# Expert tiles in alternating sizes, sixteen bf16 weight chunks, projection units in parts, and rows scattered to a region per expert

## The diff under test

The units are no longer pinned to steps: every K, Q, V and W unit is cut in four parts of two (V: four) matmuls, and the parts are spread evenly over the steps of a query block. Sums and values of a query block are copied out of PSUM by VectorE before the logarithm and the product (sums_out, values_out), and units wait for that copy. The output projection, transposes and logits of the last pair begin earlier. The top-two choice and the ranks are worked out per four token tiles (A and M in the TAIL); a token's row goes to region e of xs, at e x 2048 plus its rank, so a scatter needs no count of the other experts. xs grows from 5888 to 16384 rows and is cleared in eight transfers paced by n. The rows of a tile are gathered by number, an indirect DMA on GpSimd's queue. 16 instead of 12 chunks of each expert are staged, spread over 552 steps instead of one every second step; RG goes from 18 to 16. The tiles run in the order large, large, small, large, small, and so on. The rest of the routing arithmetic, the weight indices, and the final stage stay, with a table of row numbers (xidx) added.

```diff
-UNITS_AT = {
-    (0, 4): [("K", 0)],
-    (1, 4): [("K", 1)], (1, 6): [("K", 2)], (1, 8): [("K", 3)], (1, 10): [("K", 4)], (1, 12): [("K", 5)],
-    (2, 4): [("K", 6)], (2, 5): [("R", 0)], (2, 6): [("K", 7)], (2, 7): [("R", 1)], (2, 8): [("Q", 0)], (2, 9): [("R", 2)],
-    (2, 10): [("Q", 1)], (2, 11): [("R", 3)], (2, 12): [("Q", 2)], (2, 13): [("R", 4)], (2, 14): [("Q", 3)], (2, 15): [("R", 5)],
-    (2, 16): [("V", 0)], (2, 17): [("R", 6)], (2, 18): [("R", 7)], (2, 19): [("V", 1)], (2, 21): [("V", 2)],
-    (3, 4): [("R", 8)], (3, 5): [("V", 3)], (3, 6): [("R", 9)], (3, 8): [("R", 10)], (3, 9): [("V", 4)], (3, 10): [("R", 11)],
-    (3, 13): [("V", 5)], (3, 14): [("B", 0)], (3, 17): [("V", 6)], (3, 21): [("V", 7)],
-}
-LN_STEPS = {1: (7, 9, 11, 13), 2: (8, 12, 16, 20), 3: (8, 12, 16, 20)}
-WO_STEPS = {1: (4, 5, 6, 7, 8, 9, 10, 11), 2: (4, 6, 8, 10, 12, 14, 16, 18), 3: (4, 6, 8, 10, 12, 14, 16, 18)}
-
-TR_STEPS = {5: 0, 7: 1, 9: 2, 11: 3, 13: 4, 15: 5, 17: 6, 19: 7}
-LG_STEPS = {9: 0, 13: 1, 17: 2, 20: 3}
-
-TAIL = [("W", 0, 24), ("T", 0, 16), ("W", 0, 25), ("T", 0, 17), ("W", 0, 26), ("W", 0, 27), ("L", 0, 8), ("T", 0, 18), ("N", 0, 12),
-        ("T", 0, 19), ("W", 0, 28), ("W", 0, 29), ("L", 0, 9), ("T", 0, 20), ("N", 0, 13), ("T", 0, 21), ("W", 0, 30), ("W", 0, 31),
-        ("L", 0, 10), ("T", 0, 22), ("N", 0, 14), ("T", 0, 23), ("T", 0, 24), ("L", 0, 11), ("T", 0, 25), ("N", 0, 15)] + [
-            ("T", 0, 26), ("L", 0, 12), ("T", 0, 27), ("T", 0, 28), ("L", 0, 13), ("T", 0, 29), ("T", 0, 30), ("L", 0, 14), ("T", 0, 31), ("L", 0, 15)]
-
-
-def units_at(j, s, k):
-
-    if j < NPAIR - 1:
-        return [(u, j + 1, 8 * (j % 2) + i if u == "V" else i) for u, i in UNITS_AT.get((s, k), [])
-                if u != "V" or j < NPAIR - 2]
+PAIR_UNITS = ["K0", "K1 K2 R0 K3 R1 K4 R2", "K5 R3 K6 R4 K7 R5 Q0 R6 Q1 R7 Q2 R8 Q3 R9",
+              "V0 R10 V1 R11 V2 V3 V4 B0 V5 V6 V7"]
+LAST_TILES = [[], [0, 1], [2, 3, 4, 5], [6, 7, 8, 9, 10, 11]]
+
+PARTS = {"K": 4, "Q": 4, "V": 4, "W": 4}
+
+
+def tile_units(tt):
+
+    out = [("W", 0, 2 * tt), ("T", 0, 2 * (tt - 2)), ("W", 0, 2 * tt + 1), ("T", 0, 2 * (tt - 2) + 1), ("L", 0, tt - 3)]
...
+            out.append((w[0], j + 1, 8 * (j % 2) + int(w[1:]) if w[0] == "V" else int(w[1:])))
     return out
+
+
+def plan():
+
+    at = [[] for _ in range(NPAIR * NST)]
+    for j in range(NPAIR):
+        for s in range(4):
+            parts = [(u, q) for u in slot_units(j, s) for q in range(PARTS.get(u[0], 1))]
+            steps = list(range(3 if j < NPAIR - 1 else 5, S0[s + 1] - S0[s]))
+            for x, p in enumerate(parts):
+                at[j * NST + S0[s] + steps[x * len(steps) // len(parts)]].append(p)
+    return at
...
-TILES = [(512 * i, 512) for i in range(NBIG)] + [(512 * NBIG + 256 * i, 256) for i in range(NSML)]
+
+ORDER = [0] + [t for i in range(NSML) for t in (i + 1, NBIG + i)]
+TILES = [(512 * t, 512) if t < NBIG else (512 * NBIG + 256 * (t - NBIG), 256) for t in ORDER]
...
-RG = 18
+RG = 16
...
-STG = [hc for hc in range(HC) if hc % 11 not in (1, 3, 5, 7, 9)]
+STG = [hc for hc in range(HC) if hc not in (1, 5, 9, 13, 16, 20)]
...
-    xs = nc.dram_tensor("xs", [SLOTS, D], BF16, kind="Internal").ap()
+    xs = nc.dram_tensor("xs", [E * TOK, D], BF16, kind="Internal").ap()
...
             if kind == "K" or kind == "Q":
 
                 hw = i if kind == "K" else 2 * i
                 c0 = D if kind == "K" else 0
-                e.wait_ge(l_wqk[j % 2], 16 * (j // 2 + 1))
-                e.wait_ge(l_x[hw], 16)
-                for dc in range(8):
+                if q == 0:
+                    e.wait_ge(l_wqk[j % 2], 16 * (j // 2 + 1))
+                    e.wait_ge(l_x[hw], 16)
+                for dc in range(2 * q, 2 * q + 2):
...
+            elif kind == "M":
+
+                if i == 0:
+                    e.wait_ge(l_tri, 16)
+                e.wait_ge(v_m, i + 1)
+                e.matmul(o[:, 0:32], trib[:, 0:128], mbf[:, i * 32:i * 32 + 32], start=True, stop=True)
+                m = e.matmul(o[:, 32:64], trib[:, 128:256], mbf[:, i * 32:i * 32 + 32], start=True, stop=True)
...
         def denominator(slot):
 
-            e.wait_ge(p_pv, slot // 4 * NST + S0[slot % 4 + 1])
-            if slot >= 1:
-                e.wait_ge(a_rl, slot)
-            e.activation(lnS[0:64, :], pa[slot % 2][64:128, 0:512], AF.Ln).then_inc(a_lnl, 1)
-            e.activation(lnS[64:128, :], pa[slot % 2][0:64, 512:1024], AF.Ln).then_inc(a_lnl, 1)
-            e.wait_ge(a_lnl, 2 * slot + 2)
-            if slot >= 1:
-                e.wait_ge(v_y, 2 * slot)
-            e.activation(rden[:, :], lnS[:, :], AF.Exp, scale=-1.0).then_inc(a_rl, 1)
+            e.wait_ge(v_den, 2 * (slot + 1))
+            e.activation(den[:, :], den[:, :], AF.Ln).then_inc(a_lnl, 1)
+            e.wait_ge(a_lnl, slot + 1)
+            e.activation(den[:, :], den[:, :], AF.Exp, scale=-1.0).then_inc(a_rl, 1)
...
+        def sums_out(slot):
+
+            e.wait_ge(p_pv, slot // 4 * NST + S0[slot % 4 + 1])
+            e.tensor_copy(den[0:64, :], pa[slot % 2][64:128, 0:512]).then_inc(v_den, 1)
+            e.tensor_copy(den[64:128, :], pa[slot % 2][0:64, 512:1024]).then_inc(v_den, 1)
+
+        def values_out(slot):
+            e.tensor_copy(num[0:64, :], pa[slot % 2][0:64, 0:512]).then_inc(v_num, 1)
+            e.tensor_copy(num[64:128, :], pa[slot % 2][64:128, 512:1024]).then_inc(v_num, 1)
+
         def weighted(slot):
             j, s = slot // 4, slot % 4
             e.wait_ge(a_rl, slot + 1)
-            for hh in range(2):
-                e.tensor_tensor(y_sb[hh * 64:(hh + 1) * 64, j * TOK + s * 512:j * TOK + (s + 1) * 512],
-                                pa[slot % 2][hh * 64:(hh + 1) * 64, hh * 512:(hh + 1) * 512],
-                                rden[hh * 64:(hh + 1) * 64, :], ALU.mult).then_inc(v_y, 1)
+            e.wait_ge(v_num, 2 * (slot + 1))
+            e.tensor_tensor(y_sb[:, j * TOK + s * 512:j * TOK + (s + 1) * 512], num[:, :], den[:, :], ALU.mult).then_inc(v_y, 1)
...
+        def top_two(g):
+
+            def over4(a):
...
+            e.wait_ge(v_u1, UNO[("L", 0, 4 * g + 3)] + 1)
+            step(e.tensor_reduce(c[0], t3(lg), axis=AX.X, op=ALU.max))
+            e.tensor_tensor(t3(sh), t3(lg), over4(c[0]), ALU.subtract).then_inc(v_lg, 1)
+            e.wait_ge(a_ue, g + 1)
+            step(e.tensor_reduce(c[0], t3(u), axis=AX.X, op=ALU.max))
...
+            e.tensor_tensor(mbf[:, a], mk1, mk2, ALU.add).then_inc(v_m, 1)
...
+                for t in range(4):
+                    e.tensor_tensor(rank[:, (4 * i + t) * E:(4 * i + t + 1) * E], o[:, t * E:(t + 1) * E], cnt, ALU.add)
+                    m = e.tensor_tensor(cnt, cnt, o[:, 32 + t * E:32 + (t + 1) * E], ALU.add)
+                    if t < 3:
+                        step(m)
+                m.then_inc(v_u1, 1)
+                e.wait_ge(v_u1, u + 1)
+                a = slice(32 * i, 32 * i + 32)
+                step(e.scalar_tensor_tensor(t3(rw[7][:, a]), iota.unsqueeze(1).to_broadcast([128, 4, E]), float(TOK), t3(rank[:, a]),
+                                            ALU.mult, ALU.add))
+                step(e.tensor_tensor(rw[1][:, a], rw[7][:, a], rw[4][:, a], ALU.mult))
+                step(e.tensor_tensor(rw[2][:, a], rw[7][:, a], rw[5][:, a], ALU.mult))
+                step(e.tensor_reduce(rs[6][:, 4 * i:4 * i + 4], t3(rw[1][:, a]), axis=AX.X, op=ALU.add))
+                step(e.tensor_reduce(rs[7][:, 4 * i:4 * i + 4], t3(rw[2][:, a]), axis=AX.X, op=ALU.add))
+                step(e.tensor_copy(xpos1[:, 4 * i:4 * i + 4], rs[6][:, 4 * i:4 * i + 4]))
+                e.tensor_copy(xpos2[:, 4 * i:4 * i + 4], rs[7][:, 4 * i:4 * i + 4]).then_inc(v_xp, 1)
...
-            if staged < 2 * E * NSTG and n % 2 == 1:
-                e.wait_ge(p_pv, n)
+            if n == (NPAIR - 1) * NST:
+
+                e.wait_ge(p_u1, UNO[("K", 7, 7)] + 1)
+                e.wait_ge(p_u1, UNO[("Q", 7, 3)] + 1)
+                e.dma_start(out=wob.rearrange("p (c n) -> p c n", c=8), in_=wo.rearrange("p (c n) -> p c n", c=8)).then_inc(l_wot, 16)
+
+            while staged < min((n + 1) * 2 * E * NSTG // (NQK - 24), 2 * E * NSTG):
+                if n > 0:
+                    e.wait_ge(p_pv, n)
                 stage(staged)
                 staged += 1
...
+        e.wait_ge(l_zero, 16 * E)
+        for tt in range(NT):
+            if tt % 4 == 0:
+                e.wait_ge(v_xp, tt // 4 + 1)
+            for xpos in (xpos1, xpos2):
+                e.indirect_dma_start(out=xs, out_offset=bass.IndirectOffsetOnAxis(ap=xpos[:, tt:tt + 1], axis=0),
+                                     in_=ntok[:, tt * D:(tt + 1) * D], in_offset=None).then_inc(l_sc, 16)
...
-        e.wait_ge(l_zero, 16)
-        for tt in range(NT):
-            for pos in (pos1, pos2):
-                e.indirect_dma_start(out=xs, out_offset=bass.IndirectOffsetOnAxis(ap=pos[:, tt:tt + 1], axis=0),
```

(125 more changed lines are left out.)

178 lines of the change are left out of this document (104 added, 74 removed).

## What the kernel has to compute

```python
# x: (4, 4096, 1024) float32; 16 heads of 64; E = 8 experts, HID = 2816, top 2
Q, K, V = x @ W_Q.T, x @ W_K.T, x @ W_V.T                  # split in 16 heads
attn = einsum('bhqd,bhkd->bhqk', Q, K) * scale             # causal mask
y = einsum('bhqk,bhkd->bhqd', softmax(attn), V)
x = layernorm(x + y @ W_O.T)

normed = rmsnorm(x, norm_weight)
probs = softmax(normed @ router_weight.T)
topk_w, topk_idx = top_k(probs, 2);  topk_w = topk_w / sum(topk_w)
for e in range(8):
    gate, up = split(normed @ gate_up_weight[e].T)         # 2816 each
    moe_out += combine[..., e] * ((silu(gate) * up) @ down_weight[e].T)
x = layernorm(x + x + clip(alpha) * moe_out)
```

## Baseline

| | |
|---|---|
| device time, median of three (lowest to highest) | 2916.04 us (2909.4 to 2964.87) |
| the profiled execution: its own time / its span | 2934.15 us / 2932.3 us |
| TensorE matmul busy | 2376.1 us (81%) |
| GpSimd / ScalarE / VectorE busy | 899.6 / 892.9 / 727.2 us |
| bytes moved by DMA | 462.17 MB, mean 158 GB/s |
| HBM read / written | 608.67 / 136.84 MB |
| staging transfers | 96 of 512.0 KB and 96 of 256.0 KB |
| clearing of xs | 1 transfer of 11776.0 KB, 245.3 us to land |
| granted TensorE clock, 0 to 1000 us in stretches | 0.85 to 1.00 |
| granted TensorE clock, 1320 to 2200 us | 1.00 |

### Profiler output for the unedited kernel

How to read it: one execution, slowest core, us unless ns; L and a number is a source line. 1 busy time by engine, 2 the same in 40 slices (tenths; PEclk the granted TensorE clock), 3 DMA queues, 4 the chain that set the end, 5 groups by cost and what they waited for, 6 DMA issues and landing times.

```text
span 2932.3 us, 39217 instructions; the slowest of 8 cores (2843.3 to 2932.3 us)
## 1 busy us (share of the span) xinstructions
PE 2376.1 (81%) x12778; PEld 1161.6 (40%) x12778; DVE 727.2 (25%) x1441; ACT 892.9 (30%) x1198; POOL 899.6 (31%) x1041
## 2 busy tenths in 40 slices
PE   6889886786988897059999999999997788777730
PEld 4333332322332345024444444444445555555510
DVE  4333231322322444211212112112111111111123
ACT  0576774655678662001101101001011000001124
POOL 2223131222201000543424325225234444445221
PEclk9999997988999897579999999999999988989865
DMA  9999999999942221397859669569688999999568
GB/s 163 198 113 109 114 108 110 106 114 110 109 55 52 87 87 44 146 227 186 193 143 218 160 152 231 144 168 211 143 184 196 210 219 225 216 234 212 133 206 267
DMA packets 147516, 462.17 MB, mean 158 GB/s; under 512 B 18432, under 2 KB 42368, under 8 KB 143104
## 3 DMA queue, kind: packets, MB, share of 16 engines
q0 software_dynamic: 100432, 377.19, 70.4%
q1 hardware_dynamic: 46896, 82.49, 8.5%
HBM read 608.67 MB, written 136.84 MB: 254 GB/s over the span
## 4 chain that ended last, share of the span: by engine, by line
PE 69%; issue 10%; another core or an unknown queue 8%; ACT 6%; DVE 3%; DMA 3%; ACTq 0%; DVEq 0%; POOL 0%; SPq 0%; POOLq 0%
PE pa L527 15%; PE sc L512 14%; PE sc L506 13%; PE pa L372 7%; PE pa L450 6%; PE sc L430 5%; PE pa L382 4%; ACT pt L578 4%; PE pa L417 2%; DMA xr<-xres 2%; PE pa L390 1%; PE pa L407 1%; DMA blkb<-blk 1%; ACT lnS L547 1%
## 5 line engine op out<-in xcount | busy, mean ns | idle before, releaser
L578 ACT ACTIVATE pt<-sc,bnd 128x1024 bf16<-128x1024 f32 (+1 forms) x576 | 588.2, 1065 | 322.9 <-PE sc L430 317.9
L602 ACT ACTIVATE sil<-sc 128x512 f32<-128x512 f32 (+1 forms) x330 | 163.1, 498 | 1336.7 <-PE sc L506 1003.4
L506 PE MATMUL sc<-xt,gu 128*128 128x512 bf16 (+1 forms) x2640 | 516.2, 341 | 60.7 <-issue 34.8
L512 PE MATMUL sc<-xt,gu 128*128 128x512 bf16 (+1 forms) x2640 | 521.1, 341 | 54.5 <-issue 28.6
L527 PE MATMUL pa<-wd,hid 128*128 128x512 bf16 x2024 | 443.8, 380 | 12.8 <-issue 12.8
L890 DVE TENSOR_TENSOR hid<-sil,sc 128x512 bf16<-128x512 f32 (+1 forms) x330 | 185.1, 562 | 845.4 <-PE sc L512 366.8
L512 PEld LDWEIGHTS sc<-xt,gu 128*128 128x128 bf16 x2640 | 266.3, 102 | 256.7 <-issue 68.2
L506 PEld LDWEIGHTS sc<-xt,gu 128*128 128x128 bf16 x2640 | 264.5, 102 | 256.7 <-issue 73.6
L450 PE MATMUL pa<-pt,vv 128*128 128x512 bf16 (+3 forms) x1280 | 350.4, 365 | 7.9 <-DVE pt L735 3.6
L1015 POOL DMA_INDIRECT wd<-wdnb,widxs x180 | 172.6, 959 | 446.0 <-PE pa L527 341.3
L527 PEld LDWEIGHTS pa<-wd,hid 128*128 128x128 bf16 x2024 | 198.3, 98 | 254.5 <-issue 21.1
(11 more groups left out here) (158 smaller groups left out, 1270.3 us busy)
## 6 DMA issues: line engine op xcount, KB each, us to landing
wgub<-wgu POOLq DMA_DIRECT2D x96, 512.0 KB, 57.9
wdnb<-wdn POOLq DMA_DIRECT2D x96, 256.0 KB, 60.0
ys<-ev SPq DMA_DIRECT2D x46, 512.0 KB
xs<-zt SPq DMA_DIRECT2D x1, 11776.0 KB, 245.3
xrow<-xs SPq DMA_DIRECT2D x46, 256.0 KB
xsb<-xw POOLq DMA_DIRECT2D x8, 1024.0 KB, 37.4
xot<-xo SPq DMA_DIRECT2D x16, 512.0 KB, 3.7
xres<-xh SPq DMA_DIRECT2D x16, 512.0 KB, 2.8
```

Of the source, the lines that this page charges most:

```text
L506: m = e.matmul(pb[g % 2][:, 0:n], gu[g % RG][:, dc * 128:(dc + 1) * 128], x[:, dc * n:(dc + 1) * n], start=(dc == 0), stop=(dc == 7))
L512: m = e.matmul(pb[2 + g % 2][:, 0:n], gu[g % RG][:, D + dc * 128:D + (dc + 1) * 128], x[:, dc * n:(dc + 1) * n], start=(dc == 0), stop=(dc ...
L578: e.activation(pt[n % 3].rearrange("p (h q) -> p h q", h=2)[:, :, 0:w], sc[n % 2].rearrange("p (h q) -> p h q", h=2)[:, :, 0:w], AF.Exp, s ...
L602: e.activation(sil[g % 2][:, 0:nn], pb[g % 2][:, 0:nn], AF.Silu).then_inc(a_sil, 1)
```

## Timing with the edit

The kernel now needs 5.7% more time.

The change makes the kernel slower: the ratio of the times is 1.0574, with a 95% interval of 1.041 to 1.0738. The profiled execution takes 3076.06 us (span 3074.5 us) where that of before took 2934.15 us. In every kernel here some executions show one die (four of the eight cores) at a lower granted clock and a longer time, and they are left out of every comparison, which is why the ratio is smaller than that of the plain medians (3245.47 to 2926.93 us).

A forecast was written before the change was run, and what follows sets the result against it. The prediction took large expert tiles as bound by TensorE and small ones by weight traffic. From 2916 us it subtracted 145 (experts) and 65 (gap before them), with zero for attention, giving 2706 us, range 2610 to 2830.

The forecast's parts named there:

- I count zero: Attention: units split into parts recover some of 76.7 us of exponential waits, but weight waits of 60.5 us may recur; net zero.
- fills the DMA time that was free after 800 us: Staging a third more chunks and clearing 32 MB instead of 12 uses DMA time whose share was 0.36.
- I take 65 of 70 us: Gap from last logits to first expert matmul: 115 us falls to about 45; 65 us counted, as staging may end with routing.
- forecast at 145 us less: Expert stage: floor 1348 us instead of 1526 by alternating tiles; 145 of those 178 us taken because the rings are short.
- bound by weight traffic: The seven 256-row expert tiles, some 85 us each: DMA engines busy 0.99 of the time, TensorE 155.58 of 200 us.
- about 60 us of TensorE's time: Small expert tile between large ones: some 60 us at full clock, as one ring of weight buffers spreads the traffic.
- The forecast had 45 us: Gap between last logits and first expert matmul: routing, eight scatters and a row gather remain, about 45 us.
- The waits for the exponential: Attention: splitting units into parts should recover some of the 76.7 us TensorE spent waiting; none of it counted.
- strongest case against itself: Whole kernel about 2960 us: DMA saturated through attention, more weight waits, experts held back by staging, interleaving giving half.
- four more waits for the query and key weights (+90 us): Attention, in the case against: seven weight waits of 21.2 us come instead of three, +90 us.
- the experts held back by staging (+100 us): Start of the expert stage, in the case against: staging holds the experts back by 100 us more.
- 2706: Whole kernel: predicted time in us, range 2610 to 2830; chance of faster by over 2% 0.88.

## Afterwards

### Why the prediction was wrong

**The main cause.** Staging 16 instead of 12 of each expert's 22 weight chunks asks more of GpSimd's DMA queue than attention's time holds, and weights that TensorE needs stand behind it. Added alone to the kernel before, the four chunks made it 1.0364 times as long (1.0228 to 1.0499), by one wait of 112.2 us for the output projection's weights. Taken alone out of the changed kernel, they turned 1.0574 into 0.98 (0.9647 to 0.9953), and its last logits came at 1141.1 instead of 1334.6 us. What the whole change lost beyond the 1.0364 came with the larger clear (below).

**The step that failed.** The forecast put attention at nothing ("the queue stays full longer [...] I count zero") and charged four more chunks with 5 us, as a bound on the start of the experts: staging "fills the DMA time that was free after 800 us [...] and may end just as routing does. I take 65 of 70 us". Measured, the last logits came 165.7 us later. Two things were wrong. First, the size of the free time: from 400 to 600 us GpSimd's queue moved 22.0 MB both in the kernel before and in the changed one, with the DMA engines full. At that pace the 100.7 MB of 16 chunks (128 transfers of 512 KB and 128 of 256 KB) need 915 us and the 75.5 MB of 12 need 686 us, after a start near 100 us and before any other load in that queue is counted. In the kernel before the last staging transfer landed at 845.8 us, with the four chunks added alone at 1066.7 us; the last pair of heads and the output projection, whose weights come by the same queue, begin near 900 us. Second, what the lateness costs. The forecast saw it as a bound on the start of the experts; that never applied (in the changed kernel staging had landed at 1196.1 us, 138 us before the last logits). Whatever is issued behind the staging is late with it, and the output projection's weights are wanted first.

**The clears.** The forecast took the clearing of 32 instead of 12 MB as bytes. It also came as 65536 packets of 512 bytes, on a queue whose packets took turns one for one with the staging's (2094 against 2094 from 400 to 600 us). SyncE stood 637 us in the handing over of one clear, the normalisation weights behind it came at 1096 us, and TensorE waited 197.5 us. But that wait is only where the full DMA shows first. With the same bytes in packets of 8192 the stall went, and the kernel still took 3038.5 us, with 239 us of waits for projection weights where the changed kernel had 52.5. The clears' bytes do count: with 12.6 instead of 33.6 MB to clear (and large packets in both) the kernel took 2982.2 to 2984.6 us, some 54 us less. That is still some 130 us more than the 2853.9 us of the kernel with 12 chunks and the full clears in small packets, so the chunks weigh more than the clears.

**The expert stage, forecast at 145 us less, took 16.4 us more with the final stage.** The step was that small tiles are "bound by weight traffic", so that a small tile between large ones would take about 60 us of TensorE's time. On the slowest core small tiles took 84.7 to 91.6 us (85.3 to 87.9 before), and the profile shows no wait of TensorE for weights in them, before or after: with the DMA share at 0.79 to 0.84 in one such tile, it lost 12.2 us a tile to idle time that it puts down to no engine and no transfer. On core 5, on the other die, small tiles were bound by traffic: TensorE waited 18.3 us a tile for weights before and 12.2 after, and the tile fell from 81.1 to 76.2 us. That was the chunks' doing and not the order's: with the four chunks added alone to the kernel before it took 72.3 us. The last tile, with no further tile to fetch for, took 56.4 us in both kernels. The rings hold, by the program, 16 of 22 gate-up chunks and some 5 down chunks at a tile's start, 9.25 of 16.5 MB, and on core 5 the DMA share within the small tile was still 0.91 to 0.95. But the time is that of the slowest core. Why its small tiles take 62 to 71 us for gate and up, and core 5's 38.5 us, no run explains; it was so in either order and in the kernel before, and it stays open what holds these tiles there.

The order by itself was priced with large packets for the clears in both kernels: alternating tiles were worth 14 us of the expert and final stages as a mean over the cores (-2 to 32), and whole times showed no gain clear of noise. With 12 instead of 16 gate-up buffers each small tile took 12.6 us more, so a shorter ring costs; a longer one was not tried.

**More bf16 chunks hardly help the small tiles of the slowest core.** In the kernel before with 16 chunks they took 587.8 us in sum, against 594.9 us with 12: 7 us back for 115 us in attention. On core 5 the same step took its six small tiles before the last from 486.7 to 433.5 us, which the measured time does not see.

**What was right.** The gap between last logits and first expert matmul shrank from 115.1 to 75.2 us. The forecast had 45 us, with three quarters of the scatters gone ahead. On the slowest core only half had been issued at the last logits (16 of 32, the next at that very moment and the last at 1353.2 us); the rest of the difference is the row gather, whose four blocks VectorE copied out at 1376, 1381, 1395 and 1409 us, and slower routing steps (below). On cores 4 to 7 the gap was 38.4 to 38.9 us. The waits for the exponential went from 76.7 to 17.3 us, and from 400 to 600 us TensorE had 170.9 instead of 146.0 us of work; the forecast counted nothing for this. Units in parts and the copies out of PSUM came together, so which of them did it is not shown. With 12 chunks it shows in the time: last logits 27.8 us earlier than before even with a wait of 55.6 us left.

The forecast's strongest case against itself, 2960 us (measured 3076), had the DMA saturated through attention, and that part happened. Its two prices did not: it had four more waits for the query and key weights (+90 us) and the experts held back by staging (+100 us), and those waits came to 52.5 us instead of 60.5, while staging held no expert back. That 2960 lies nearer to the measured time than 2706 is in part luck. At 1.5% above the time before it counts as within 2%, which got a chance of 8%; slower by more, which is what happened, got 4%.

### What to carry to other kernels

A background copy is priced by the pace at which its queue moved while it was full (here 22.0 MB per 200 us), not by the idle share of the DMA engines later on; and the question to ask is which load stands behind it in the same queue, and when that is wanted. What follows as a proposal, and no run here tried it: issue the loads that the critical path needs ahead of a bulk copy, or on another queue. A clear in large packets no longer held up the queue that issued it, and took its bytes from the copy instead. Before a tile is called bound by weight traffic, look on the slowest core for waits for weights: a DMA share near 1 is not such a wait. Where the waits are there, count for each ring what it holds at the tile's start.

### What was not expected of the hardware

Some of VectorE's small routing steps stood far apart, and on one die alone. The timeline of VectorE in the changed kernel on core 3, during the last eight scatters (start, length, what; in brackets the idle time before it):

```profile
1350.56 0.17 DVE L923 TENSOR_SCALAR rs<-rs 128x8 f32<-128x8 f32 x1 [1.29 <-DVE rs L922]
1351.30 0.17 DVE L924 SCALAR_TENSOR_TENSOR rs<-rs,rs 128x8 f32<-128x8 f32 x1 [0.57 <-DVE rs L923]
1352.76 0.17 DVE L925 TENSOR_TENSOR rs<-rs,rs 128x8 f32<-128x8 f32 x1 [1.29 <-DVE rs L924]
```

and the same steps in the kernel before on core 1, where GpSimd was waiting:

```profile
1184.35 0.17 DVE L829 TENSOR_SCALAR rs<-rs 128x8 f32<-128x8 f32 x1
1184.62 0.17 DVE L830 SCALAR_TENSOR_TENSOR rs<-rs,rs 128x8 f32<-128x8 f32 x1
1184.89 0.17 DVE L831 TENSOR_TENSOR rs<-rs,rs 128x8 f32<-128x8 f32 x1
```

Each step is as long as before, 0.17 us, but the steps stand 0.74 to 1.46 us apart instead of 0.27. It lasts from 1345 us to about 1358 us, and by the sum of those idle times routing lost some 10 us. That GpSimd's scatters cause it suggests itself and is not shown. They come every 1.24 us, each 0.97 us long, from 1334.60 us on, yet from 1343.18 to 1345.47 us VectorE's steps beside them stood 0.27 to 0.33 us apart; the last began at 1353.19 us, and the slow steps outlive it by some 4 us. On cores 4 to 7 the same scatters ran beside the same steps and no step waited so: on core 5 the line that stands at 1350.56 us above ran at 1332.78 us, the next 0.27 us behind it, with scatters from 1320.80 to 1339.36 us. All six kernels with the new routing show it so, idle times of 4.8 to 16.2 us in sum on cores 0 to 3 and none on cores 4 to 7. TensorE's idle times in the small tiles, up to 1.7 us each and put down to nothing, are there on the slowest core and absent on core 5 as well; whether the two have one cause is open.

The Trainium skill's page "SBUF — State Buffer", section "SBUF: two separate sides", says that VectorE (in a two-port mode, or with two SBUF inputs against a GpSimd operation that reads SBUF) and GpSimd take one shared port pair by an exclusive lock, held for a whole instruction. The trace does not bear that lock out as the cause here, since cores 4 to 7 had the same instructions side by side without the idle times.
